# A two-network graph kernel on one core: relations gathered in the last stage, look-ups and comparisons spread over two layers, four slots in the node-row stage, half of a copy beside the counting

## The chip, the core and the metric

The kernel runs on one core of a Trainium2 chip. The time is that of the device, in microseconds (us). TensorE (PE in the rows) multiplies, VectorE (DVE) and ScalarE (ACT) work on tiles in SBUF and PSUM, GpSimd (POOL) issues the indirect DMAs (gathers and scatters of rows by an index), and SyncE (SP) issues the plain ones. Each engine runs its own list of instructions in order and waits on semaphores for the others.

## What is computed

There are 50000 nodes with 256 features and 12500 edges, padded to 100 tiles of 128.

```
h = relu(layernorm(x));  first network, three times:
    e   = relu((h[dst] - h[src]) @ theta.T + h[src] @ phi.T)
    agg = segment_max(e, src), 0 where a node has no edge
    h   = relu((agg - mean(agg)) * rsqrt(var(agg) + eps) * gamma + beta)
x = x + h
h = relu(layernorm(x));  second network:
    m    = clifford(h[src] * rel[edge_type], msg_w, msg_b) * sigmoid(rel[edge_type] @ gate_w + gate_b)
    m   *= max(deg_src[src] * deg_dst[dst], 1) ** -0.5
    x    = x + clifford(h + segment_sum(m, dst), upd_w, upd_b)
```

A Clifford-linear map is a product with a 256 x 256 matrix built from four 64 x 64 blocks. `dst` comes in ascending order, `src` does not.

## The kernel before

The program is a row of seven stages. Between two stages stands a barrier of all engines, so a stage takes as long as its slowest engine and nothing but a running DMA reaches over the border.

- `setup` (to 54 us in the trace) loads indices and weights and writes `rel_table`: 500 rows of 257 numbers, a relation's 256 features and its gate.
- `count_nodes` (to 202 us). VectorE writes one-hot tiles, TensorE counts with them how many edges leave and enter each node, and VectorE makes `table` of it, which SyncE writes to `node_table` (a row of four numbers for each node). Beside that, GpSimd gathers for each of the 100 tiles the 128 rows of `rel_table` that its edges name (`gather_relation`, L420), ScalarE keeps the gate column (L522), and SyncE stores the tile to the array `relations` in edge order (`store_relation`, L426). Eight buffers turn. SyncE writes `node_table` (L532) only behind all 100 stores.
- `rank_and_layer0` (to 697 us). A loop over 50 chunks of 256 edges. GpSimd's turn is: scatter the finished rows of chunk c (two DMAs, L601), copy the indices of chunk c+3, and gather its node rows from `x` (four DMAs, L594). VectorE's turn is: finish chunk c (L667), count equal keys, the statistics of chunk c+2 (L618, which wait for its gathers), place the edges of c+1. ScalarE also issues in each turn one DMA that copies 1000 rows of `x` to the output (L701).
- `first_maxima` (to 841 us) scans the first layer's maxima.
- `layers` (to 1384 us) does layers 1 and 2 (n = 0 and 1 in the loops). The first half of each: ScalarE makes features, TensorE multiplies them (`products`, L1054), VectorE copies a chunk out of PSUM (`copy_rows`, L1105), SyncE stores it to `projected` (L971). GpSimd meanwhile looks up 100 tiles in `node_table` (L991), then waits for the stores and gathers rows of `projected` (L1001), with which the second half (the scans) begins. In layer 1 VectorE also runs `first_in_group` (L1131): for each of the 100 edge tiles it compares the tile's `dst` with the keys of its group of four, over 128, 256, 384 or 512 columns. SyncE loads the keys (`load_keys`, L978), 512 numbers to all partitions, for two chunks at a time into one of two buffers: the load for chunks c+2 and c+3 stands in SyncE's list behind the store of chunk c-1 and needs comparison c-1.
- `last_rows` (to 1605 us), the node-row stage, a loop over 50 chunks. TensorE turns features, VectorE adds them to the row (`add_row`, L1297 to L1303) and makes the scales of the layernorm (`scales`, L1308 and L1309), ScalarE takes the root and normalises (L1232), GpSimd scatters (L1205). SyncE's list is: store chunk c's normalised row (L1191, waits for ScalarE), then load the row of chunk c+4 (L1186, four buffers). At its end VectorE forms the degree scales of all 100 tiles and multiplies them by the gates.
- `nodes_and_messages` (to 2332 us). 98 turns of 512 nodes, each step s of which also carries a share of the messages: 3 chunks in 5 steps (`CHUNK_AT`, chunk j at step 2 + 5j//3), and groups of two chunks (`GROUP_AT`). VectorE multiplies chunk j by its relation (`times_relation`, L1585) three steps ahead of the chunk's step; SyncE loads that relation tile from `relations` (L1383). GpSimd gathers the 100 tiles of `projected` (L1413) as fast as it can, and then scatters the 25 groups with an addition to the output (L1423), each when its sums are ready and the output rows that it adds to have been stored.

`staged` and `steps` write the loops: a pair (a, f) runs f for chunk s + a in step s, in the order of the pairs. Group n's comparisons and sums need chunks 2n and 2n+1.

Of the kernel before, what the change touches and what calls it, by code (L numbers as in the profile page):

```python
# [4 lines left out]
F32 = mybir.dt.float32  # L5
BF16 = mybir.dt.bfloat16
I32 = mybir.dt.int32
ALU = mybir.AluOpType
# [21 lines left out]
COPY = N // CHUNKS  # L30
# [96 lines left out]
def program(nc, x, src, dst, typ, thetas, phis, gammas, betas, rel, msg_w, msg_b, upd_w, upd_b, gate_w, gate_b, out):  # L127
    ctx = ExitStack()
    with ctx:
# [11 lines left out]
        m.relations = dram("relations", (EP, D + 1), F32)  # L141
# [43 lines left out]
        m.scale = m.gates  # L185
# [226 lines left out]
RELS = 8  # L412


def gather_relation(g, m, t, rel, q, turn, rel_in, rel_out, gate_kept):

    if turn > 0:
        g.wait_ge(rel_out[q], turn * 16)
        g.wait_ge(gate_kept, t - RELS + 1)
    g.indirect_dma_start(out=rel[:, q, :], out_offset=None, in_=m.rel_table,  # L420
                         in_offset=bass.IndirectOffsetOnAxis(ap=m.gidx[:, 2, t:t + 1], axis=0)).then_inc(rel_in[q], 16)


def store_relation(sp, m, t, rel, q, turn, rel_in, rel_out):
    sp.wait_ge(rel_in[q], (turn + 1) * 16)
    sp.dma_start(m.relations[t * P:t * P + P, :], rel[:, q, :]).then_inc(rel_out[q], 16)  # L426


def count_nodes(nc, m):
# [11 lines left out]
    rel = sb("rel_c", [P, RELS, D + 1], F32)  # L441
    gate_kept = sem("gate_kept")
    rel_in = [sem(f"rel_in{q}") for q in range(RELS)]
    rel_out = [sem(f"rel_out{q}") for q in range(RELS)]
# [5 lines left out]
    with nc.Block() as block:  # L450
# [62 lines left out]
        @block.gpsimd  # L513
        def _(g):
# [22 lines left out]
def rank_and_layer0(nc, m):  # L537
# [32 lines left out]
    with nc.Block() as block:  # L570
# [102 lines left out]
        def _(a):  # L673
# [26 lines left out]
            def copy_nodes(c, q, turn):  # L700
                a.dma_start(m.out[bass.ds(c * COPY, COPY), :], m.x[bass.ds(c * COPY, COPY), :]).then_inc(m.copied, 16)  # L701
# [222 lines left out]

def layers(nc, m):
# [9 lines left out]
    t2 = sb("t2_l", [P, 8, 2], F32)  # L935
    keys = summed[:, :, :, :].rearrange("p q h e -> p q (h e)")
# [3 lines left out]
    keys_in = [sem(f"keys_in{q}") for q in range(2)]  # L940
    looked_up = sem("looked_up")
    compared = Signal(sem("compared"), 3)
# [5 lines left out]
    by_layer = range(1, L)  # L948
# [13 lines left out]
    with nc.Block() as block:  # L962
        @block.sync
        def _(sp):
            for n, l in enumerate(by_layer):
# [8 lines left out]
                def load_keys(c, q, turn):  # L974

                    if q % 2 == 0:
                        sp.wait_ge(compared.sem, compared.free(c, 3))
                        sp.dma_start(keys[:, q // 2, :], bass.AP(tensor=m.dst_row.tensor, offset=c * CW, ap=[[0, P], [1, GW]]))\  # L978
                          .then_inc(keys_in[q // 2], 16)

                if n == 0:
                    staged(sp, CHUNKS, SLOTS, (2, load_keys), (0, store))
                else:
                    staged(sp, CHUNKS, SLOTS, (0, store))

        @block.gpsimd
        def _(g):
            for n, l in enumerate(by_layer):
                for t in range(TILES):
                    to = (m.src_info, m.dst_info)[n]  # L990
                    g.indirect_dma_start(out=to[:, t, :], out_offset=None, in_=m.node_table,  # L991
                                         in_offset=bass.IndirectOffsetOnAxis(ap=m.gidx[:, n, t:t + 1], axis=0)).then_inc(looked_up, 16)
# [655 lines left out]
```

## Time and profile before

| | us |
|---|---|
| median of 3 runs | 2334.62 (2333.31 to 2337.42) |
| the profiled execution's own time | 2334.49 |
| its span, first to last instruction | 2332.8 |
| TensorE busy | 1737.3 (74%) |
| VectorE busy | 1526.1 (65%) |
| GpSimd busy | 1242.2 (53%) |
| ScalarE busy | 1060.5 (45%) |
| mean granted TensorE clock | 0.884 |

The shares are means over seven stages with different limits. TensorE is busy all the time only in the last stage; the chain of work that ended last is TensorE's there. For the other stages the question is which engine or DMA reaches the stage's end last.

### The profile page before, as it was taken

Reading aid. Unit: us, or ns where it says so; the run is one execution under the profiler, and the core shown is the slowest. Engines: PE = TensorE matmul, PEld = TensorE weight load, DVE = VectorE, ACT = ScalarE, POOL = GpSimd, SP = SyncE. Lnnn points to the kernel's source line nnn. Section 1 sums busy time; section 2 is a strip of 40 time slices with the busy share of each in tenths; the row PEclk is TensorE's granted clock in tenths of the full one; section 3 lists DMA queues with packets and bytes.
Section 4 is the critical chain, followed back from the end, with each engine's and each line's share of the span. In section 5 each row is a group of like instructions: output and inputs, shape, how many; then the busy total and the mean of one; then the engine's idle time right before and its main releaser. Section 6 shows DMA issues by size and latency. Waiting matters only on the chain. (4 is left out here: it accounts for less than half of the span.)

```text
span 2332.8 us, 36961 instructions
## 1 busy us (share of the span) xinstructions
PE 1737.3 (74%) x9170; PEld 1437.1 (62%) x9170; DVE 1526.1 (65%) x4869; ACT 1060.5 (45%) x2845; POOL 1242.2 (53%) x1333
## 2 busy tenths in 40 slices
PE   2733777777755568499887965554999999999995
PEld 1312566666643356377775754453888888888884
DVE  3952666666647867477435766666878787787873
ACT  0112344444425672066814645554555555555552
POOL 0775666666636767776777635455775223222112
PEclk9976899988885579799998988877999999999997
DMA  2885667776666436599346856665887667667563
GB/s 63 189 202 145 233 232 239 249 228 228 234 193 117 108 98 185 99 96 93 107 133 81 93 70 186 190 190 183 292 258 198 199 188 201 187 195 204 180 184 107
DMA packets 227498, 399.87 MB, mean 171 GB/s; under 512 B 56509, under 2 KB 166127, under 8 KB 226587
## 3 DMA queue, kind: packets, MB, share of 16 engines
q1 hardware_dynamic: 160186, 219.64, 30.1%
q0 software_dynamic: 65600, 127.71, 28.8%
q10 hardware_dynamic: 1600, 51.20, 6.1%
q8 instruction: 50, 0.82, 0.1%
q14 instruction: 62, 0.50, 0.1%
HBM read 244.31 MB, written 209.83 MB: 195 GB/s over the span
## 5 line engine op out<-in xcount | busy, mean ns | idle before, releaser
L1423 POOL DMA_INDIRECT out<-big,first_dst x100 | 158.1, 1581 | 430.8 <-issue 310.6
L1490 PE MATMUL banks<-upd,wt 128*128 128x256 f32 x1568 | 371.8, 380 | 0.0
L1490 PEld LDWEIGHTS banks<-upd,wt 128*128 128x128 f32 x1568 | 299.1, 191 | 43.7
L1001 POOL DMA_INDIRECT own_rows<-projected,pidx x200 | 189.0, 945 | 81.7 <-issue 41.7
L991 POOL DMA_INDIRECT meta<-node_table,gidx x200 | 194.9, 974 | 70.3 <-issue 60.6
L1578 DVE TENSOR_TENSOR xs<-banks,xs 128x512 f32<-128x512 f32 x196 | 135.0, 689 | 106.4 <-PE banks L1490 105.9
L1023 ACT ACTIVATE big<-summed_l 128x256 f32 (+1 forms) x200 | 81.5, 409 | 267.5 <-DVE summed_l L1119 267.5
L1435 ACT ACTIVATE h_m<-h_m,nmr_m,rstd_m 128x256 f32<-128x256 f32 x392 | 202.4, 593 | 0.4 <-DVE nmr_m L1573 0.4
L1444 ACT ACTIVATE wt<-banks 128x512 f32<-128x512 f32 x196 | 115.5, 594 | 170.2 <-PE banks L1480 169.8
L1111 DVE TENSOR_TENSOR_SCAN maxima_l<-reset,maxima_l,banks 128x256 f32<-128x256 f32 (+1 forms) x200 | 138.4, 734 | 82.2 <-PE banks L1075 81.3
L1066 PE MATMUL banks<-big,wt 128*128 (+1 forms) x800 | 190.9, 381 | 0.0
L1054 PE MATMUL banks<-wt,big 128*128 128x256 f32 x800 | 179.5, 385 | 10.8 <-DVE own_rows L1105 8.2
L748 PE MATMUL banks<-wt,hT 128*128 128x256 f32 x800 | 187.2, 388 | 0.0
L1054 PEld LDWEIGHTS banks<-wt,big 128*128 128x128 f32 x800 | 151.7, 192 | 38.8 <-issue 14.0
L739 PE MATMUL banks<-ident,h 128*128 128x128 f32 x400 | 70.7, 334 | 134.4 <-ACT h L685 134.3
L1205 POOL DMA_INDIRECT out<-base_x,last_src x100 | 98.4, 984 | 128.2 <-DVE base_x L1298 112.7
L1066 PEld LDWEIGHTS banks<-big,wt 128*128 128x128 f32 x800 | 152.8, 191 | 21.0
L748 PEld LDWEIGHTS banks<-wt,hT 128*128 128x128 f32 x800 | 151.6, 195 | 18.9
L739 PEld LDWEIGHTS banks<-ident,h 128*128 128x128 f32 x400 | 55.6, 170 | 153.9 <-ACT h L685 153.8
L601 POOL DMA_INDIRECT sorted_edges<-row,place x100 | 99.1, 991 | 93.5 <-DVE row L667 68.8
L420 POOL DMA_INDIRECT rel_c<-rel_table,gidx x100 | 96.2, 962 | 88.9 <-POOLq L204 53.4
L618 DVE BATCH_NORM_STATS2 stats<-xd 128x6 f32<-128x256 f32 x100 | 41.8, 418 | 152.3 <-DMA xd<-in_x,gi 152.3
(255 smaller groups left out, 4208.2 us busy)
## 6 DMA issues: line engine op xcount, KB each, us to landing
xs<-out SPq DMA_DIRECT2D x98, 512.0 KB, 4.8
out<-xs SPq DMA_DIRECT2D x98, 512.0 KB, 3.1
out<-in_x ACTq DMA_DIRECT2D x50, 1000.0 KB, 5.6
projected<-own_rows SPq DMA_DIRECT2D x100, 256.0 KB, 2.2
relations<-rel_c SPq DMA_DIRECT2D x100, 128.5 KB
rows_f<-sorted_edges SPq DMA_DIRECT2D x50, 256.0 KB, 2.8
xrow<-sorted_edges SPq DMA_DIRECT2D x50, 256.0 KB
projected<-hrow SPq DMA_DIRECT2D x50, 256.0 KB, 2.2
```

The source lines that it names most:

```text
L739: last = pe.transpose(ps[:, side, kh * CW + u * P:kh * CW + u * P + P], h[:, 2 * side + u, kh * P:kh * P + P], m.ident[:, :])
L748: last = pe.matmul(ps[:, 2, u * D:u * D + D], hT[:, n, u * P:u * P + P], m.wt[:, 0, n // 2, n % 2, :], start=(n == 0), stop=(n == 3))
L991: g.indirect_dma_start(out=to[:, t, :], out_offset=None, in_=m.node_table, in_offset=bass.IndirectOffsetOnAxis(ap=m.gidx[:, n, t:t + 1], a ...
L1001: g.indirect_dma_start(out=rows[:, 2 * q + u, :], out_offset=None, in_=m.projected, in_offset=bass.IndirectOffsetOnAxis(ap=m.pidx[:, 2 * c ...
L1054: last = pe.matmul(ps[:, q, u * D:u * D + D], m.feat[:, kh, at_u:at_u + P], m.wt[:, l, 0, kh, :], start=(kh == 0), stop=(kh == 1))
L1066: last = pe.matmul(ps[:, SLOTS + q, h * CW:h * CW + CW], m.wt[:, l, 1, kh, h * P:h * P + P], m.feat[:, kh, at(c)], start=False, stop=True, ...
L1111: last = v.tensor_tensor_scan(maxima[:, q % 2, h, :], m.reset[:, bass.ds(c * CW, CW)], ps[:, q, h * CW:h * CW + CW], maxima[:, 1 - q % 2, ...
L1423: g.indirect_dma_start(out=m.out, out_offset=bass.IndirectOffsetOnAxis(ap=m.first_dst[:, t:t + 1], axis=0), in_=rows[:, t, :], in_offset=N ...
L1435: last = a.activation(row, row, ACT.Relu, bias=nmr[:, c % 2, n:n + 1], scale=rstd[:, c % 2, n:n + 1])
L1444: a.activation(hT[:, c % 2, 2 * b:2 * b + 2, :], ps[:, b, :].rearrange("p (g k) -> p g k", g=2), ACT.Copy).then_inc(hT_ready, 1)
L1490: last = pe.matmul(ps[:, 2 + b, n * D:n * D + D], hT[:, c % 2, 2 * b + n, kh * P:kh * P + P], m.upd[:, kh, :], start=False, stop=True, ski ...
L1578: v.tensor_tensor(half, ps[:, 2 + b, :].rearrange("p (g k) -> p g k", g=2), half, ALU.add).then_inc(res_ready, 1)
```

## The change

- `count_nodes` gathers and stores no relations any more, and `relations` is gone. ScalarE issues 24 DMAs that copy 1000 rows each of `x` to the output (`EARLY`, `COPY_EARLY`).
- `rank_and_layer0` copies the other 26000 rows, 520 in each of its 50 turns.
- `layers`: GpSimd looks up 80 tiles in layer 1 and 80 in layer 2, instead of 100 and 100. `first_in_group` does one tile per chunk in each layer, instead of two per chunk in layer 1 alone. The keys are loaded in both layers, 25 times each.
- `last_rows`: four slots of `x2` instead of two (`XS`), three of the statistics; `add_row` runs two chunks ahead of `scales` instead of one; features are made three ahead. The scales are formed for the first 60 tiles.
- `nodes_and_messages`: GpSimd gathers per chunk two tiles of `projected`, then two tiles of `rel_table`, then (in the first 20 chunks) looks up two of the 40 tiles that are left. VectorE multiplies by the relation one chunk per step (`mult_step`), after a small product of scale and gate. Message chunks stand one step later. At step 28 VectorE and ScalarE form the scales of the last 40 tiles.

```
-COPY = N // CHUNKS
+EARLY = 24
+COPY_EARLY = 1000
+COPY = (N - EARLY * COPY_EARLY) // CHUNKS
 # count_nodes
-        @block.gpsimd
-            for t in range(TILES):
-                gather_relation(g, m, t, rel, t % RELS, t // RELS, rel_in, rel_out, gate_kept)
         @block.scalar
-            for t in range(TILES):
-                a.wait_ge(rel_in[t % RELS], (t // RELS + 1) * 16)
-                a.activation(m.gates[:, t:t + 1], rel[:, t % RELS, D:D + 1], ACT.Copy).then_inc(gate_kept, 1)
+            for k in range(EARLY):
+                part = slice(k * COPY_EARLY, (k + 1) * COPY_EARLY)
+                a.dma_start(m.out[part, :], m.x[part, :]).then_inc(m.copied, 16)
         @block.sync
-            for t in range(TILES):
-                store_relation(sp, m, t, rel, t % RELS, t // RELS, rel_in, rel_out)
-            for q in range(RELS):
-                sp.wait_ge(rel_out[q], len(range(q, TILES, RELS)) * 16)
             sp.wait_ge(table_ready, 1)
...
+LOOKED = 80
+DST_EARLY = 60
 # layers
+                        ahead_of = (q + 2 * n) % GT
+                        sp.wait_ge(compared[n].sem, compared[n].free(c, 3))
+                        sp.dma_start(keys[:, q // 2, :], bass.AP(tensor=m.dst_row.tensor, offset=c * P + (n * CHUNKS - ahead_of) * P,
+                                                                 ap=[[0, P], [1, GW]])).then_inc(keys_in[n][q // 2], 16)
...
+                    k, u = q // 2, (q + 2 * n) % GT
+                    v.wait_ge(keys_in[n][k], (turn + 1) * 16)
+                    v.scalar_tensor_tensor(junk_k[:, to:to + u * P + P], keys[:, k, 0:u * P + P], m.numbers[:, bass.ds(c + n * CHUNKS, 1), 1],
+                                           first_to[:, GW - P - u * P:GW], ALU.is_equal, ALU.mult,
+                                           accum_out=before[:, bass.ds(c + n * CHUNKS, 1)]).then_inc(compared[n].sem, 1)
+                staged(v, CHUNKS, SLOTS, (0, first_in_group), (0, copy_rows))
...
 # last_rows
-            steps(CHUNKS, (2, features), (0, normalise), (1, root))
+            steps(CHUNKS, (3, features), (1, root), (0, normalise))
-            steps(CHUNKS, (1, add_row), (0, scales))
+            steps(CHUNKS, (2, add_row), (0, scales))
...
 # nodes_and_messages
-            steps(TURNS, (5, load_relations), (4, load), (3, load_keys), (0, store))
+            steps(TURNS, (4, load), (3, load_keys), (0, store))
 # its GpSimd list, behind the two gathers of projected
+                if j >= LD:
+                    g.wait_ge(hr_ready, j - LD + 1)
+                for u in range(2):
+                    t = 2 * j + u
+                    g.indirect_dma_start(out=rel[:, j % LD, u, :], out_offset=None, in_=m.rel_table,
+                                         in_offset=bass.IndirectOffsetOnAxis(ap=m.gidx[:, 2, t:t + 1], axis=0)).then_inc(rel_in[j % LD], 16)
+                for t in range(DST_EARLY + 2 * j, min(DST_EARLY + 2 * j + 2, TILES)):
+                    look_up(g, m, 1, t, looked_up)
...
-    return 2 + 5 * j // 3
+    return 3 + 5 * j // 3
+def mult_step(j):
+    return j - 1
```

How the instructions stand now is shown at three places. GpSimd at the start of the last stage, before; `big` is the message row, `out` the output:

```order
L1413 DMA big<-projected,meta 128x256 x100
L1419 TENSOR_LOAD need
L1419 ISA x2
L1423 DMA out<-big,first_dst 50000x256 x4
```

and now, where `rel_m` is the relation tile and `meta` the looked-up table row:

```order
L1403 DMA big<-projected,meta 128x256 x2
L1409 DMA rel_m<-rel_table,gidx 128x257 x2
L904 DMA meta<-node_table,gidx 128x4 x2
L1403 DMA big<-projected,meta 128x256 x2
L1409 DMA rel_m<-rel_table,gidx 128x257 x2
```

Six DMAs stand for each of the first 20 chunks where there were two, four for each of the other 30, and the first scatter stands behind them all.

VectorE at the start of layer 1's first half, before; `maxima_l` only takes the comparison's unused output, `own_rows` is what is stored:

```order
L1100 COPY c_out<-banks 128x256
L1131 SCALAR_TENSOR_TENSOR maxima_l,before_l<-summed_l,numbers,junk_l 128x128
L1131 SCALAR_TENSOR_TENSOR maxima_l,before_l<-summed_l,numbers,junk_l 128x256
L1105 COPY own_rows<-banks 128x512
L1131 SCALAR_TENSOR_TENSOR maxima_l,before_l<-summed_l,numbers,junk_l 128x384
L1131 SCALAR_TENSOR_TENSOR maxima_l,before_l<-summed_l,numbers,junk_l 128x512
L1105 COPY own_rows<-banks 128x512
```

and now:

```order
L1096 COPY c_out<-banks 128x256
L1125 SCALAR_TENSOR_TENSOR maxima_l,before_l<-summed_l,numbers,junk_l 128x128
L1101 COPY own_rows<-banks 128x512
L1125 SCALAR_TENSOR_TENSOR maxima_l,before_l<-summed_l,numbers,junk_l 128x256
L1101 COPY own_rows<-banks 128x512
L1125 SCALAR_TENSOR_TENSOR maxima_l,before_l<-summed_l,numbers,junk_l 128x384
L1101 COPY own_rows<-banks 128x512
L1125 SCALAR_TENSOR_TENSOR maxima_l,before_l<-summed_l,numbers,junk_l 128x512
L1101 COPY own_rows<-banks 128x512
```

One comparison stands between two copies instead of two; the same pattern, begun at 384 columns, stands in layer 2.

VectorE at the start of the node-row loop, before; `x_5` and `base_x` are the two sums of `add_row`, `nmr_x` ends `scales`:

```order
L1303 BN_AGGR mv_x<-stats_x 128x2 x2
L1297 TENSOR_TENSOR x_5<-banks,xrow 128x512
L1298 TENSOR_TENSOR base_x<-banks,xrow 128x512
L1300 BN_STATS stats_x<-x_5 128x6 x2
L1303 BN_AGGR mv_x<-stats_x 128x2 x2
L1308 RECIPROCAL rstd_x<-std_x 128x2
L1309 SCALAR_TENSOR_TENSOR nmr_x<-mv_x,rstd_x 128x2
```

and now:

```order
L1295 BN_AGGR mv_x<-stats_x 128x2 x2
L1289 TENSOR_TENSOR x_5<-banks,xrow 128x512
L1290 TENSOR_TENSOR base_x<-banks,xrow 128x512
L1292 BN_STATS stats_x<-x_5 128x6 x2
L1295 BN_AGGR mv_x<-stats_x 128x2 x2
L1289 TENSOR_TENSOR x_5<-banks,xrow 128x512
L1290 TENSOR_TENSOR base_x<-banks,xrow 128x512
L1292 BN_STATS stats_x<-x_5 128x6 x2
L1295 BN_AGGR mv_x<-stats_x 128x2 x2
L1302 RECIPROCAL rstd_x<-std_x 128x2
L1303 SCALAR_TENSOR_TENSOR nmr_x<-mv_x,rstd_x 128x2
```

One more `add_row` stands ahead of the first scales, so the scales of chunk c follow the row of chunk c+2. SyncE's list in this loop is as it was: the store of chunk c, then the load of chunk c+4.

## Rows read from the trace of the kernel before

**Rows 1.** Stretches: us, busy PE, PEld, DVE, ACT, POOL; clock, DMA share, GB/s.
```profile
1384.00:1605.00 221.00, 114.60 (x652) 98.76 (x652) 133.58 (x431) 113.98 (x253) 98.39 (x100) 0.78 0.56 171
1605.00:2332.00 727.00, 686.51 (x3648) 599.44 (x3648) 547.61 (x1672) 379.23 (x786) 256.74 (x200) 0.97 0.68 202
```

**Rows 2.** Timeline, end of counting: start, duration, engine, line; SPq issues a DMA.
```profile
150.89 0.61 DVE L487 CAST table<-cntf 128x512 int32<-128x512 f32 x1
...
197.34 0.80 SPq L532 DMA_DIRECT2D node_table<-table  x2
202.28 0.33 SPq L575 DMA_DIRECT2D keys_of_chunk<-keys  x1
```

**Rows 3.** DMA queue of the copy, 205 to 700 us: packets, MB, share.
```profile
q10 hardware_dynamic: 1600, 51.20, 28.7%
```

**Rows 4.** Timeline, ranking stage: its first chunk, then two turns near 400 us.
```profile
207.73 0.96 POOL L594 DMA_INDIRECT xd<-in_x,gi  x1 [0.30 <-issue]
...
210.49 0.43 DVE L618 BATCH_NORM_STATS2 stats<-xd 128x6 f32<-128x256 f32 x1 [7.59 <-DMA xd<-in_x,gi]
...
402.94 1.00 POOL L601 DMA_INDIRECT sorted_edges<-row,place  x1 [1.39 <-DVE row L667]
...
410.24 0.95 POOL L594 DMA_INDIRECT xd<-in_x,gi  x1 [0.30 <-issue]
...
414.92 0.43 DVE L618 BATCH_NORM_STATS2 stats<-xd 128x6 f32<-128x256 f32 x1 [2.54 <-DMA xd<-in_x,gi]
...
419.98 0.74 DVE L667 TENSOR_SCALAR row<-banks 128x256 f32<-128x256 f32 x2
```

**Rows 5.** Timeline, layers 1 and 2: comparisons, copies, load of keys, first gather.
```profile
850.07 0.35 DVE L1131 SCALAR_TENSOR_TENSOR maxima_l<-summed_l,numbers,junk_l 128x128 bf16<-128x128 f32 x1 [4.48 <-DMA summed_l<-dst_row]
...
859.38 0.61 DVE L1131 SCALAR_TENSOR_TENSOR maxima_l<-summed_l,numbers,junk_l 128x384 bf16<-128x384 f32 x1
...
860.59 0.69 DVE L1105 COPY own_rows<-banks 128x512 f32<-128x512 f32 x1
...
862.03 0.37 SPq L978 DMA_DIRECT2D summed_l<-dst_row  x1
...
866.33 0.35 DVE L1131 SCALAR_TENSOR_TENSOR maxima_l<-summed_l,numbers,junk_l 128x128 bf16<-128x128 f32 x1 [1.64 <-DMA summed_l<-dst_row]
...
973.03 0.95 POOL L1001 DMA_INDIRECT own_rows<-projected,pidx  x1 [0.30 <-issue]
...
1130.95 0.69 DVE L1105 COPY own_rows<-banks 128x512 f32<-128x512 f32 x1 [1.03 <-PE banks L1054]
```

**Rows 6.** Instances of two lines: least, median, greatest ns, first and last start.
```profile
L991 POOL DMA_INDIRECT meta<-node_table,gidx x200: 940/944/1468, 842.0 to 1232.0; - x100
...
L1297 DVE TENSOR_TENSOR x<-banks,xrow x50: 691/692/693, 1396.5 to 1590.3; 128x512 f32<-128x512 f32 x50
```

**Rows 7.** Timeline, node-row stage: a row's sum, and the load issued after it.
```profile
1486.59 0.69 DVE L1297 TENSOR_TENSOR x<-banks,xrow 128x512 f32<-128x512 f32 x1 [1.32 <-ACT hrow L1232]
...
1490.78 0.47 SPq L1186 DMA_DIRECT2D xrow<-sorted_edges  x1
```

**Rows 8.** DMA issues of the execution: count, KB each, median us to landing.
```profile
rows_f<-sorted_edges SPq DMA_DIRECT2D x50, 256.0 KB, 2.8
...
rel_c<-rel_table,gidx POOLq DMA_INDIRECT x100, 4.6
```

**Rows 9.** Timeline, last stage: first gather, first and sixth group of scatters, a message.
```profile
1606.35 0.99 POOL L1413 DMA_INDIRECT big<-projected,meta  x1 [11.58 <-POOLq L204]
...
1735.49 1.62 POOL L1423 DMA_INDIRECT out<-big,first_dst  x1 [0.30 <-issue]
...
1759.25 0.86 DVE L1585 SCALAR_TENSOR_TENSOR big<-big,gates,rel_m 128x256 f32<-128x256 f32 x2
...
1802.27 1.55 POOL L1423 DMA_INDIRECT out<-big,first_dst  x1 [7.69 <-issue]
...
2306.05 1.55 POOL L1423 DMA_INDIRECT out<-big,first_dst  x1 [34.80 <-SPq L1405]
```

More of the change, by code:

```diff
@@ L409, in _ @@
             last.then_inc(msg_ps, 1)
[L412 to L426, printed above, removed]
 def count_nodes(nc, m):
@@ L922, in _, with look_up, scales_of @@
             chain(v.tensor_copy(m.pidx[:, :], m.meta[:, :, M_POS].bitcast(I32)))
+LOOKED = 80
+DST_EARLY = 60
+def look_up(g, m, end, t, looked_up):
+    to = (m.src_info, m.dst_info)[end]
+    g.indirect_dma_start(out=to[:, t, :], out_offset=None, in_=m.node_table,
+                         in_offset=bass.IndirectOffsetOnAxis(ap=m.gidx[:, end, t:t + 1], axis=0)).then_inc(looked_up, 16)
+def scales_of(v, m, tiles, degree, chain, degree_ready, root_ready):
+    v.tensor_copy(degree[:, 0, tiles], m.src_info[:, tiles, 2])
+    chain(v.tensor_copy(degree[:, 1, tiles], m.dst_info[:, tiles, 1]))
+    chain(v.tensor_tensor(degree[:, 2, tiles], degree[:, 0, tiles], degree[:, 1, tiles], ALU.mult))
+    v.tensor_scalar(degree[:, 0, tiles], degree[:, 2, tiles], 1.0, None, ALU.max).then_inc(degree_ready, 1)
+    v.wait_ge(root_ready, 1)
+    chain(v.reciprocal(m.scale[:, tiles], degree[:, 1, tiles]))
 def layers(nc, m):
@@ L935, in layers @@
     t2 = sb("t2_l", [P, 8, 2], F32)
+    by_layer = range(1, L)
     keys = summed[:, :, :, :].rearrange("p q h e -> p q (h e)")
@@ L988, in _ @@
             for n, l in enumerate(by_layer):
[L989 to L992, printed above, removed]
+                if n == 0:
+                    for t in range(LOOKED):
+                        look_up(g, m, 0, t, looked_up)
+                else:
+                    for t in range(LOOKED, TILES):
+                        look_up(g, m, 0, t, looked_up)
+                    for t in range(DST_EARLY):
+                        look_up(g, m, 1, t, looked_up)
                 g.wait_ge(cout_done, l * 16)
@@ L1089, in _ @@
                 v.sem_inc(sum_ready[n].sem, sum_ready[n].ahead)
-                if n == 0:
-                    v.sem_inc(compared.sem, compared.ahead)
-                    v.memset(first_to[:, 0:GW - P], 1.0)
-                    chain(v.tensor_copy(first_to[:, GW - P:GW], m.earlier[:, 0, 0:P]))
+                v.sem_inc(compared[n].sem, compared[n].ahead)
+                if n > 0:
+                    v.wait_ge(squared[n - 1].sem, squared[n - 1].done(CHUNKS - 1))
+                v.memset(first_to[:, 0:GW - P], 1.0)
+                chain(v.tensor_copy(first_to[:, GW - P:GW], m.earlier[:, 0, 0:P]))
                 for h in range(2):
@@ L1263, in turn @@
                 last.then_inc(x_ps, 1)
-            steps(CHUNKS, (1, turn))
+            steps(CHUNKS, (0, turn))
         @block.vector
@@ L1591, in plus_bias @@
                     t = 2 * j + u
-                    last = v.scalar_tensor_tensor(rows[:, t, :], m.msgb[:, :], m.scale[:, t:t + 1], ps[:, 5, u * D:u * D + D], ALU.mult, ALU.add)
+                    last = v.scalar_tensor_tensor(rows[:, t, :], m.msgb[:, :], m.gates[:, t:t + 1], ps[:, 5, u * D:u * D + D], ALU.mult, ALU.add)
                 last.then_inc(msg_ready, 1)
```

121 lines of the change are left out of this document (50 added, 71 removed).

## The prediction

> **What bounds the kernel now.** Barriers cut the program into stages, so I ask of each stage what reaches its end last, and add up. I read the page's busy shares and the chain of waits first: the chain names only TensorE, and only for the last stage. Then the busy times by stretch [rows 1]: there TensorE works 686.5 of 727 us at a clock of 0.97; in the node-row stage no engine works more than 134 of 221 us, so latencies set it. Then the timeline at each border.
>
> The counting stage ends at 202.3 us, though VectorE has the table ready at 151.5: the write of the table stands behind 100 stores of relations [rows 2]. The ranking stage turns on a loop of two turns: VectorE's finish, GpSimd's scatters and gathers, the gathers' landing, the statistics, the next finish but one. GpSimd's scatter at 402.94 follows a finish that ended 0.87 before; the finish but one after it ends at 420.72: 18.7 us, or 9.33 a turn. Of the 18.7, 4.68 are the last gather's landing (410.24 to 414.92), where the stage's first chunk, without a copy beside it, shows 2.76 [rows 4]. In each layer's first half GpSimd's 100 look-ups end last: the first gather of rows follows the last look-up by no more than the 0.30 between any two DMAs (973.03 in layer 1) [rows 5].
>
> **Counting stage: -45.5 us.** The 100 gathers, stores and gate copies go. What is late next is the table: ready at 151.5, and from the table's write to the next stage's start the trace shows 4.94 us (197.34 to 202.28) [rows 2]. So the stage ends at 156.5 instead of 202.3: -45.8, and I leave 0.3 for the new issues. The 24 copies hide if they are through by then. The copy's queue took 28.7% of 495 us for 1600 packets [rows 3], so 142 us of all 16 engines; 24 of 50 are 68 us. Begun at 57 they end near 125. Should they not, the table's write shares its engines with them, as the last gather does with a copy in rows 4, for some 2 us; bounds -43 and -46.
>
> The Trainium skill's page "DMA: Bandwidth & Descriptors" (Specifications) puts the memory limit of one core at about 358 GB/s. Counting read and write of each byte, 24.6 MB would by that rule need an estimated 137 us and run to 194; this case's queue row moved a byte in and out at about twice that pace, so I let the row decide and keep the rule as a rival.
>
> **Ranking stage: -30 us.** The copy's DMA falls from 1000 to 520 rows. The copy's own engine time falls from 2.84 us a turn (142/50) to 1.48. It lies over the gathers, whose last landing is 1.92 us longer than without it (4.68 against 2.76). If that delay falls to about 0.6, because a copy half as long is through before the last gather's rows move, the loop loses 1.3 us per two turns: 0.65 x 48 = 31, taken as 30. Bounds: no earlier landing gives 0. At best GpSimd's own turn binds, 402.94 to 411.18 and 0.30 more, 8.54 us [rows 4], so 9.33 - 8.54 = 0.79 x 48 = 38. I stand near the upper end since half the copy more than covers what delayed the last gather.
>
> **Layers 1 and 2: -33 us.** The look-ups of layer 1 go from 842.0 to 973.03, 1.31 us each; in layer 2 the last begins at 1232.0 and they take 0.95 + 0.30. The median is 944 ns and the longest 1468 [rows 5, 6]: in layer 1 some are slowed while VectorE compares. With half the comparisons beside them I take 1.28, so 80 end at 944.5; layer 2's end 25 us earlier, at 1208. What is late next is the stores, and these hang on the keys. A load of keys lands 4.3 us after its issue (862.03 to 866.33); it is issued 0.75 us after the copy that ends the last pair on its buffer (861.28) [rows 5]. So four chunks cost 0.75 + 4.3 + the larger pair's work. A pair of chunks was four comparisons; now it is at most those of 384 and 512 columns and two copies: 1.21 + 2 x 0.65 = 2.5 (859.38 to 861.28 holds the two comparisons and one copy). Together 7.55 us for four chunks, 1.89 a chunk, above TensorE's 1.72 (a copy of 0.69 and 1.03 of wait) [rows 5]. From the first comparison at 850.07 on: 12 x 7.55 = 90.6, the last pair 2.5, the last store about 2.5: 945.6, and 973.0 - 945.6 = 27.4. In layer 2 the first comparison can come about 1.2 us after the copy at 1130.95 [rows 5]; the same sum ends at 1227.7, 5.6 before 1233.3. The new comparisons themselves hide on VectorE under TensorE; what costs is the keys' loads, now in both layers. Bounds: if only TensorE and the look-ups bind, the gathers start at 944 and 1217: -29 and -16, -45 in all. A landing of 4.7 costs 12 x 0.4 more in each, -23.
>
> By the same page ("Anatomy of one DMA") a DMA takes about 2.0 us and its bytes at 436 GB/s, an estimated 2.6 us for the keys' 256 KB. With that, four chunks would cost 5.9 us and TensorE would bind: the -45 above, a rival below. The row says 4.3, and I go by it.
>
> **Node-row stage: -15 us.** Now 3.95 us a chunk (1396.5 to 1590.3 over 49) [rows 6]; VectorE needs 2.6 of it, GpSimd 2.57. Four slots take ScalarE's normalising out of VectorE's way, which would give -60. But SyncE's list is unchanged: the load of chunk c+4 waits behind the store of chunk c, that is behind its scales, and these now stand one `add_row` later. In the trace the load goes out 4.19 us after the sum that precedes its scales (1486.59 to 1490.78) [rows 7]; that sum was chunk c+1's, now it is chunk c+2's. Its landing is not shown; the like load in another stage has 2.8 [rows 8], and I take 3.0 beside the scatters. So row c+4 can be added 4.19 + 3.0 + 0.1 = 7.3 us after row c+2: 3.65 a chunk, 0.3 x 48 = 14.5, and a shorter tail (60 tiles' scales) 0.5. Bounds: landing 2.2 (the stage's own stores) gives 3.25, -34; landing 4.0 gives 4.15, +10.
>
> **Last stage: +8 us.** TensorE has the same instructions and is full; anything that holds it adds. GpSimd now spends on each of the first 20 chunks six DMAs at 0.95 to 0.99 and 0.30 [rows 5, 9]: 7.6 us. Chunk j's relations land at 1606.35 + 3.8 (three DMAs ahead of it) + 4.6 + 7.6 j = 1614.7 + 7.6 j [rows 8, 9]; for j = 20, at 1766.7. VectorE wants them in step 19, which stands at 1759.25 before [rows 9] and about 2.5 earlier with messages one step later: 1756.8. So it waits until it is 9.9 us late. Some 2.5 us of that TensorE does not feel, since it needs `results` only a good half step later: +7.4. From chunk 20 on four DMAs, 5.1 us, are faster than a step (about 7). The late scales add 0.5, the 50 small products (0.2 us each, on an engine busy 75%) nothing. If landings take 3.0 and the slack is 4: +4; if they take 7 and VectorE gets tight: +20. The scatters begin only when the gathers end, at about step 47, 1965 us. Six groups stood behind one another at 13.4 us (1735.49 to 1802.27 is five) [rows 9]; group 22 then starts at 1965 + 22 x 13.4 = 2260, and the group after it only at 2306 anyway, waiting for the output's stores. So this costs nothing while the pace stays under 15.
>
> **The sum.** 45.5 + 30 + 33 + 15 - 8 = 115.5; 2334.5 (the profiled execution's own time, 0.1 from the median) - 115.5 = 2219.
>
> **Rivals.** (a) The keys do not bind, as the page's rule has it: -45 for -33, 2207. For it: the copies need only 1.72 us a chunk from TensorE; against: VectorE waits 1.64 us for the keys even at the slower pace [rows 5]. Chance 0.12. (b) The node rows' load lands in time for a pace of 2.7: -60 for -15, 2174. It needs a landing of about 1.1 us, which no row has. With part of it (a load that lands in 2.2), 2200. Chance 0.15 for 2170 to 2200. (c) The copy's gain is only moved: early copies run at the rule's pace into the ranking stage, or half a copy delays the last gather as a whole one does: 2219 + 30 = 2249, at most. For it: the gathers still share every engine with the copy; against: rows 3. Chance 0.15. (d) Slower than before: GpSimd sets the pace of the last stage's first half. It would have to add 115 us over 49 chunks, so a chunk at 7.1 + 2.5 = 9.6 us, 1.6 us for each of six DMAs, or 2.4 for four. The scatters with an addition do take 1.55 + 0.3 [rows 9], the gathers 1.29. From 1.6 a DMA on, it decides; at 1.8, 2345. Chance 0.01. A mild form, landings of 7 us or more, gives 2240 to 2265: 0.07. My forecast, 2200 to 2240: 0.50.
>
> **How the numbers follow.** The range takes in the forecast, (a), most of (b), (c) and most of the mild (d): 2175 to 2260. A change of 0.2% is about what a measurement here can tell. All cases but (d) are faster by far more: faster 0.98, within 0.01, slower 0.01.
>
> **What would show it.** Right: the ranking stage starts at 157; in layer 1 the first gather of `projected` comes 103 to 105 us into the stage and VectorE still waits for `dst_row`; `add_row` comes every 3.6 us and waits for `xrow`, not for ScalarE; in the last stage VectorE waits for `rel_m` until step 20, TensorE idles some 8 us more, the last scatter stays where the last store puts it. Wrong: a copy still running at 157, an `add_row` every 2.7 us, or scatters that end the program.

## The result and the profile after

The changed kernel takes 2246.06 us (median of 4 runs, 2244.89 to 2247.23) where the kernel before takes 2334.17: a ratio of 0.962, with a 95% interval of 0.9603 to 0.9637. It is faster by 88 us. The forecast was 2219 with a range of 2175 to 2260: the side and the range held, but 27 us of the gain did not come. The profiled execution took 2244.99 us, span 2243.3; it is 89.5 us below the profiled one of before.

SyncE's first DMA of each stage marks its start (in the table; for counting it is the start of the trace). Timeline of SyncE, kernel after: start, duration, issuing line, count.

```profile
147.32 0.80 SPq L503 DMA_DIRECT2D node_table<-table  x2
152.73 425.37 SPq L546 DMA_DIRECT2D keys_of_chunk<-keys  x50
614.05 0.38 SPq L782 DMA_DIRECT2D meta<-sorted_edges  x1
...
761.94 0.36 SPq L960 DMA_DIRECT2D projected<-c_out  x1
...
1019.52 0.34 SPq L960 DMA_DIRECT2D projected<-c_out  x1
```

The node-row stage begins so at 1275.62 and the last at 1495.58. The same marks of the kernel before give this table (us):

| stage | starts, before | starts, after | length before | after | change | forecast |
|---|---|---|---|---|---|---|
| setup and counting | 0 | 0 | 202.3 | 152.7 | -49.5 | -45.5 |
| ranking | 202.28 | 152.73 | 495.4 | 461.3 | -34.1 | -30 |
| first maxima | 697.65 | 614.05 | 148.0 | 147.9 | -0.1 | 0 |
| layer 1 | 845.61 | 761.94 | 281.5 | 257.6 | -23.9 | -27.4 |
| layer 2 | 1127.12 | 1019.52 | 257.1 | 256.1 | -1.0 | -5.6 |
| node rows | 1384.23 | 1275.62 | 221.4 | 220.0 | -1.4 | -15 |
| last stage | 1605.64 | 1495.58 | 727.2 | 747.7 | +20.5 | +8 |
| sum | | | | | -89.5 | -115.5 |

**Counting.** The table is written at 147.32 and the next stage starts 5.4 us later (4.9 in [rows 2]). The early copies are through long before: from 132 to 134 us the DMA engines' share is 0.02 and from 134 to 147, until the table is written, 0.00. Busy times by stretch, kernel after (columns as in [rows 1]; the last three are clock, DMA share, GB/s; the 0.16 of the last stretch is the table's write):

```profile
57.00:120.00 63.00, 50.66 (x320) 25.18 (x320) 62.83 (x321) 0.00 (x0) 0.00 (x0) 0.97 0.99 325
120.00:135.00 15.00, 11.97 (x78) 5.96 (x79) 15.00 (x78) 0.00 (x0) 0.00 (x0) 1.00 0.82 274
135.00:152.00 17.00, 2.21 (x14) 1.72 (x12) 9.52 (x19) 0.00 (x0) 0.00 (x0) 0.61 0.16 62
```

**Ranking.** Long stretches now run at GpSimd's own pace: scatter to scatter 8.5 us, each 0.30 behind the DMA ahead of it, where it waited 1.39 for VectorE in [rows 4]. Timeline of GpSimd:

```profile
339.05 0.95 POOL L565 DMA_INDIRECT xd<-in_x,gi  x1 [0.30 <-issue]
340.30 1.00 POOL L572 DMA_INDIRECT sorted_edges<-row,place  x1 [0.30 <-issue]
...
348.82 1.00 POOL L572 DMA_INDIRECT sorted_edges<-row,place  x1 [0.30 <-issue]
```

VectorE's waits for the gathers over the whole stage, before and after (us, times, longest), fall by 35.3 us, which is what the stage gained:

```profile
DVE stats L618 <- DMA xd<-in_x,gi: 152.3, 49, 7.6
...
DVE stats L589 <- DMA xd<-in_x,gi: 117.0, 49, 7.9
```

**Layers.** Waits in the first halves of layers 1 (762 to 866 us) and 2 (1019.5 to 1124): who waited for what, us, times, longest.

```profile
DVE maxima_l L1125 <- DMA summed_l<-dst_row: 43.3, 20, 4.8
...
POOL own_rows L996 <- DMA projected<-own_rows: 3.7, 1, 3.7
...
DVE maxima_l L1125 <- DMA summed_l<-dst_row: 43.8, 22, 4.4
POOL own_rows L996 <- DMA projected<-own_rows: 20.3, 1, 20.3
```

VectorE waits for the keys in both layers, and GpSimd has done its look-ups and waits 3.7 and 20.3 us for the last store. A load of keys and the comparison that waited for it (timeline, to be set beside [rows 5]):

```profile
771.87 0.37 SPq L972 DMA_DIRECT2D summed_l<-dst_row  x1
...
776.88 0.62 DVE L1125 SCALAR_TENSOR_TENSOR maxima_l<-summed_l,numbers,junk_l 128x384 bf16<-128x384 f32 x1 [1.09 <-DMA summed_l<-dst_row]
...
1123.23 0.94 POOL L996 DMA_INDIRECT own_rows<-projected,pidx  x1 [20.33 <-DMA projected<-own_rows]
```

The comparison starts 5.0 us after the issue here, and 4.7 us after it at the loads before and behind this one, for 4.3 in [rows 5]. Over all comparisons that waited for their keys it is 4.0 to 5.2 us, median 4.6; before the change 4.1 to 4.8, median 4.4. Four chunks take 7.7 us in layer 1 and 7.8 in layer 2 (first to 49th comparison, over 12). The first gather of `projected` comes 102.5 and 103.7 us into the layers, for 127.4 and 106.2 before.

**Node rows.** Timeline of a row's sum, the load issued behind the store that follows it, and the sum that waits for that load:

```profile
1389.37 0.69 DVE L1289 TENSOR_TENSOR x<-banks,xrow 128x512 f32<-128x512 f32 x1 [2.59 <-DMA xrow<-sorted_edges]
...
1393.55 0.47 SPq L1178 DMA_DIRECT2D xrow<-sorted_edges  x1
...
1397.31 0.69 DVE L1289 TENSOR_TENSOR x<-banks,xrow 128x512 f32<-128x512 f32 x1 [2.71 <-DMA xrow<-sorted_edges]
```

4.18 us to the issue, as [rows 7] had it (4.19), then 3.76 to the sum that waits for the row: 7.94 us for two chunks. (The profile's median from issue to landing is 3.6 us for these loads, 2.9 to 5.1.) What VectorE waited for before this sum, in all (us, times), before and after:

```profile
  ACT hrow L1232: 44.9, 34
  PE banks L1261: 24.9, 15
...
  DMA xrow<-sorted_edges: 48.1, 21
  PE banks L1253: 19.5, 7
```

VectorE no longer waits for ScalarE's `hrow`, but for `xrow`, and a smaller part of the time still for TensorE.

**Last stage.** The waits of VectorE and of TensorE in it, and GpSimd's 24th group of scatters, the line that answers to the last of [rows 9]:

```profile
DVE gates L1585 <- DMA rel_m<-rel_table,gidx: 20.0, 15, 3.0
...
PE banks L1513 <- DVE big L1595: 8.3, 5, 3.7
```

```profile
2216.25 1.55 POOL L1421 DMA_INDIRECT out<-big,first_dst  x1 [34.80 <-SPq L1395]
```

VectorE waits 20 us for relation tiles, none of which stood in the trace before. The scatters have caught up: the group waits 34.80 us for the stores of the output, to the hundredth what it waited before. Counted from its start, and by SyncE's stores, the stage is 13.2 us behind the one of before at step 20, 14.0 at step 50, 17.1 at step 80 and 20.3 at step 90.

### The profile page after: what moved, and what is told of

Same layout as the page of the kernel before. It is cut to its first block and busy times, and to the rows that moved or that the text cites. A ratio compares the mean times of both kernels' runs of the same rounds, so it can differ in the third digit from the quotient of the medians.

```text
span 2243.3 us, 36842 instructions
## 1 busy us (share of the span) xinstructions
PE 1743.7 (78%) x9170; PEld 1442.8 (64%) x9170; DVE 1523.9 (68%) x4925; ACT 1038.7 (46%) x2746; POOL 1248.9 (56%) x1333
## 5 line engine op out<-in xcount | busy, mean ns | idle before, releaser
L1049 PEld LDWEIGHTS banks<-wt,big 128*128 128x128 f32 x800 | 152.8, 193 | 40.4 <-issue 15.5
L1197 POOL DMA_INDIRECT out<-base_x,last_src x100 | 98.4, 984 | 127.4 <-DVE base_x L1290 102.8
L1484 PE MATMUL banks<-ident,h_m 128*128 128x128 f32 x784 | 120.3, 277 | 32.9 <-ACT h_m L1433 32.9
L1409 POOL DMA_INDIRECT rel_m<-rel_table,gidx x100 | 96.2, 962 | 73.1 <-DVE big L1588 50.9
L1562 DVE BATCH_NORM_STATS2 stats_m<-h_m 128x6 f32<-128x256 f32 x392 | 136.8, 412 | 0.1
```

The costliest lines, as they stand in the source:

```text
L1049: last = pe.matmul(ps[:, q, u * D:u * D + D], m.feat[:, kh, at_u:at_u + P], m.wt[:, l, 0, kh, :], start=(kh == 0), stop=(kh == 1))
L1484: last = pe.transpose(ps[:, b, n * D + kh * P:n * D + kh * P + P], h[:, c % 3, 2 * b + n, kh * P:kh * P + P], m.ident[:, :])
L1562: last = v.bn_stats(stats[:, n, :], h[:, c % 3, n, :])
```

## The experiments

They ran on three chips, where the kernel before takes 2315 to 2322 us. On the first ran the variants with the load alone moved, with later multiplications, with four key buffers and without early copy; on the third the two further edits of the combined version and both together; the others on the second, and there alone the changed kernel was run again. So whole times are compared with care, and each variant goes stage by stage: a barrier ends each stage, and the stages that a variant leaves alone are its control. Over all these runs an unchanged stage takes 152.2 to 153.1 us (counting), 460.9 to 466.3 (ranking), 251.1 to 254.6 (either layer), 217.3 to 220.7 (node rows) and 747.0 to 748.9 (last stage). The layers of the first result, 257.6 and 256.1, are longer than any of these; why is not known. The reference:

> The changed kernel itself, as the reference for the runs beside it, on the chip that they use. Both theories: 0.962 of the time before; if this chip runs the layers some 8 us faster, as the four earlier variants did against the first profile, 2236 to 2242 us.

Measured: 2239.33 us, 0.9664 (0.9647 to 0.9681). Its stages in the profiled execution (span 2238.2): counting to 152.8, ranking 464.0, first maxima 148.0, layers 252.1 and 253.1, node rows 220.4, last stage 747.9.

**What sets the node-row stage.** One number in SyncE's list:

```
-            steps(CHUNKS, (3, load), (0, store))
+            steps(CHUNKS, (4, load), (0, store))
```

> The changed kernel, with one number changed in SyncE's list of the node-row stage: the row of chunk c+4 is loaded ahead of the store of chunk c, not behind it. Theory A: the pace of 3.92 us a chunk is the issue 4.18 us after the sum of row c+2 plus a landing of 3.76, over two chunks. The same path then spans three chunks, 2.65 us, about what VectorE needs (2.6), so 2.65 to 2.9 a chunk and a node-row stage of 160 to 170 us for 220: the whole in 2188 to 2196 us for 2246. Rival B: the pace is the way of x2 through the normalising (four slots bring nothing since another wait has the same length): 3.5 a chunk or more, 2226 or more.

Measured: 2214.5 us, 0.9559 (0.9533 to 0.9586). The node-row stage takes 192.4 us, 28 less, at 3.36 us a chunk: the load was the bound, but the gain is half of what theory A said, and the pace is below rival B's 3.5. VectorE now waits for TensorE before its sums (44 times, 40.0 us), for `xrow` once. What binds next is seen in the timeline of this variant:

```profile
1382.31 0.69 DVE L1289 TENSOR_TENSOR x<-banks,xrow 128x512 f32<-128x512 f32 x1 [0.37 <-PE banks L1253]
...
1384.75 0.16 DVE L1303 SCALAR_TENSOR_TENSOR nmr_x<-mv_x,rstd_x 128x2 f32<-128x2 f32 x1
...
1384.95 1.09 ACT L1224 ACTIVATE hrow<-x,nmr_x,rstd_x 128x256 f32<-128x256 f32 x2 [0.71 <-DVE nmr_x L1303]
...
1385.94 1.08 ACT L1212 ACTIVATE big<-big,coef 128x256 f32<-128x256 f32 x2
...
1387.07 0.66 PE L1246 MATMUL banks<-ident,big 128*128 128x128 f32 x4 [1.21 <-ACT big L1212]
...
1388.87 0.69 DVE L1289 TENSOR_TENSOR x<-banks,xrow 128x512 f32<-128x512 f32 x1 [0.37 <-PE banks L1253]
```

Row c+2 is summed (first line); the scales and the normalising of chunk c follow; behind it on ScalarE stand the features of chunk c+4 (L1212), which TensorE needs for row c+4: 6.56 us over two chunks. (TensorE's granted clock is higher too, 0.92 from 1290 to 1440 us for 0.84 in the changed kernel from 1300 to 1480; what that gives was not separated.) So the features were moved too:

```
-            steps(CHUNKS, (3, load), (0, store))
+            steps(CHUNKS, (4, load), (0, store))
...
-            steps(CHUNKS, (3, features), (1, root), (0, normalise))
+            steps(CHUNKS, (5, features), (1, root), (0, normalise))
```

> The changed kernel with the load ahead of the store and ScalarE's features five chunks ahead for three. Theory A: what binds with the load alone moved (3.36 us a chunk) is the way sum of row c+2, scales, normalising, features c+4 behind it on ScalarE, TensorE's turn, sum of row c+4: 6.6 us over two chunks. With features early, VectorE (2.6) or GpSimd (2.57) binds: 2.65 to 2.8 a chunk, a node-row stage of 158 to 166 us, 54 to 60 below the changed kernel. Rival B: TensorE's turns or the scatters bind near 3.3: no gain over 28 us.

Measured: 2182.81 us, 0.9413 (0.9397 to 0.9428); the node-row stage 161.5 us, 2.73 a chunk. Theory A holds. The third variant has the load and the features moved too, and takes the four slots, and the orders of instructions that came with them, away again:

```
     LD = 4
-    XS = 4
+    XS = 2
...
-            steps(CHUNKS, (3, load), (0, store))
+            steps(CHUNKS, (4, load), (0, store))
...
-            steps(CHUNKS, (3, features), (1, root), (0, normalise))
+            steps(CHUNKS, (5, features), (0, normalise), (1, root))
...
-            steps(CHUNKS, (2, add_row), (0, scales))
+            steps(CHUNKS, (1, add_row), (0, scales))
```

> As load_feat, but with two slots of x2, add_row one chunk ahead of the scales, and ScalarE's order, as before the change. Theory A: with two slots row c+2 waits until chunk c is normalised, which stands behind the sum of row c+1: 3.9 to 4.0 us a chunk, as before the change, whatever the loads do: the node-row stage at 217 to 222 us. So four slots are worth 1.2 us a chunk, once the load is out of the way. Rival B: the slots are of no matter and the load's place is all: 2.7 to 3.0 a chunk here too.

Measured: 2238.01 us, 0.9657 (0.9641 to 0.9673); the stage 218.9 us, 3.91 a chunk. Theory A holds here too. The sums of the two variants, first with four slots and then with two: instances (least, median, greatest ns; first and last start) and what they waited for.

```profile
L1289 DVE TENSOR_TENSOR x<-banks,xrow x50: 658/692/693, 1284.7 to 1418.6; 128x512 f32<-128x512 f32 x50
its engine sat idle before it (us, times) until:
  DMA xrow<-sorted_edges: 5.1, 5
```

```profile
L1289 DVE TENSOR_TENSOR x<-banks,xrow x50: 669/692/693, 1279.0 to 1470.4; 128x512 f32<-128x512 f32 x50
its engine sat idle before it (us, times) until:
  ACT hrow L1224: 57.3, 43
```

Two slots hold the stage at 3.91 even with the loads early; with four slots the late load holds it at 3.92. The change removed the one bound and, with `add_row` a chunk further ahead of `scales`, made the other as long.

**What the last stage waits for.** In the changed kernel VectorE multiplies chunk j in step j-1, though the chunk's message products stand in step 3 + 5j//3. Here it does so two steps later:

```
 def mult_step(j):
-    return j - 1
+    return j + 1
...
-MULT_AT = {s: [j for j in range(CHUNKS) if mult_step(j) == s] for s in range(-1, CHUNKS)}
+MULT_AT = {s: [j for j in range(CHUNKS) if mult_step(j) == s] for s in range(-1, CHUNKS + 2)}
```

> The changed kernel, with VectorE multiplying chunk j by its relation in step j+1 of the last stage for step j-1. Theory A: the 20 us that VectorE waits for relation tiles in the first 20 steps hold TensorE up by 11 to 13 us. Two steps later every tile has landed: no wait for them, the last stage 735 to 738 us for 747.7, the whole 2234 to 2237. Rival B: TensorE is held by the traffic of the six DMAs a chunk (later rows, slower copies), and the order on VectorE is of no matter: the last stage at 745 or more, the whole 2243 or more.

Measured: 2227.21 us, 0.961 (0.9587 to 0.9633); the last stage 735.1 us for 747.9 (747.0 to 748.9 in the variants beside it, on the same chip). Theory A's stage time holds; its whole, 2234 to 2237, was set from the slower first result. VectorE's waits in its first 190 us:

```profile
DVE xs L1580 <- PE banks L1494: 15.9, 14, 2.0
DVE h_m L1558 <- DMA xs<-out: 12.5, 1, 12.5
DVE rstd_m L1574 <- ACT std_m L1446: 9.8, 27, 0.4
```

No wait for `rel_m` is left, and by the stores the stage stands 0.5 us behind the kernel before at step 20, where the changed kernel stood 13.1 behind (13.2 in the first result). So nearly the whole loss up to there was VectorE waiting in its list for tiles that nobody needed yet. About 8 us stay: 3.8 come between steps 20 and 80, and 3.9 between 80 and 85, where the last messages now stand; step 90 is 7.5 behind.

**What sets the layers.** Four key buffers for two. To make room, `crow` and `c_out` lie in other tiles that are free at that time. The lines that load the keys:

```
-                        sp.wait_ge(compared[n].sem, compared[n].free(c, 3))
-                        sp.dma_start(keys[:, q // 2, :], ...)
+                        sp.wait_ge(compared[n].sem, compared[n].free(c, 7))
+                        sp.dma_start(keys_of[q // 2], ...)
...
-                staged(sp, CHUNKS, SLOTS, (2, load_keys), (0, store))
+                staged(sp, CHUNKS, 2 * SLOTS, (6, load_keys), (0, store))
```

> The changed kernel, with four key buffers for two in the layers, loaded six chunks ahead. Theory A: the keys' landing sets the first halves. Freed of it, the look-ups bind in layer 1 (the first gather 99 us into the layer for 102.6) and TensorE in layer 2 (90 to 94 for 103.7): 13 to 17 us less, the whole 2229 to 2233. Rival B: stores or copies take as long whatever the keys do: within 4 us of 2246.

Measured: 2223.19 us, 0.9585 (0.9561 to 0.9609). GpSimd's first gather of each layer in this variant:

```profile
864.04 0.94 POOL L998 DMA_INDIRECT own_rows<-projected,pidx  x1 [0.30 <-issue]
...
1106.57 0.94 POOL L998 DMA_INDIRECT own_rows<-projected,pidx  x1 [9.41 <-DMA projected<-own_rows]
```

The layers begin at 766.61 and 1015.02, so the first gathers come after 97.4 and 91.6 us: in layer 1 the look-ups bind (0.30 behind the last), in layer 2 the stores, at TensorE's pace. The layers take 248.4 and 240.7 us for 252.1 and 253.1, 16 less, as theory A has it (13 to 17); its whole, 2229 to 2233, is missed by the difference between the chips.

**What the smaller copy is worth.**

```
-EARLY = 24
+EARLY = 0
```

> The changed kernel, with no copy beside the counting: all 50000 rows in the 50 turns of the ranking stage, 1000 each, as before the change. Theory A: the 34 us that the ranking stage lost come from the smaller copy alone: the stage at 493 to 496 us for 461.3, the counting as long as now (to 152.7), the whole 2278 to 2281. Rival B: part of the ranking stage's gain has another source, or the copy beside the counting costs time there: the whole 2265 or less.

Measured: 2268.64 us, 0.9792 (0.9767 to 0.9817).

```profile
152.74 455.29 SPq L546 DMA_DIRECT2D keys_of_chunk<-keys  x50
646.45 0.38 SPq L782 DMA_DIRECT2D meta<-sorted_edges  x1
```

The ranking stage takes 493.7 us, 27 to 33 more than the other variants on that chip with the smaller copy (464.0 in the reference), and counting ends where it did: the early copy costs nothing there, and the ranking stage's gain is the copy's. The stage lies in theory A's range; the whole lies between the two theories, since A's was set from the slower first result.

**All of it together**, with the look-ups spread anew (75 in layer 1, 87 in layer 2, 38 in the last stage):

> The changed kernel with the load ahead of the store, features five chunks ahead, relations multiplied two steps later, four key buffers, and look-ups 75 in layer 1, 87 in layer 2, 38 in the last stage. Theory A (each stage's gain stands by itself behind the barriers): 57 + 12 + 17 + 5 = 91 us below the changed kernel. Rival B: a faster stage hands less to the next (copies not through, a slower clock): below 75.

Measured: 2145.13 us, 0.9254 (0.9233 to 0.9274), 94 us below the changed kernel on the same chip. The layers take 480.7 us together for 505.2, the node rows 160.5 and the last stage 736.5. The gains add, as theory A said. Two further edits on this version, alone and together:

```
-EARLY = 24
+EARLY = 32
```

> The combined kernel with 32000 rows copied beside the counting for 24000, and 360 for 520 in each turn of the ranking stage. Theory A: the ranking stage still waits for gathers behind the copy (8.81 us a turn, GpSimd's own list 8.54): 4 to 10 us less there; the early copy, at the rate of the first 24 DMAs (63 us at full use), is through at about 152, so the counting stage grows by 0 to 3: 2140 to 2145 less 1 to 9. Rival B: what is left of the wait has nothing to do with the copy's size: the ranking stage within 2 us of 463, and the whole the same or longer.

```
-    return 3 + 5 * j // 3
+    return 2 + 5 * j // 3
-    return j + 1
+    return j
```

> The combined kernel with message chunks one step earlier again, as before the change, and the relations multiplied in step j. Theory A: of the 9 us by which its last stage is still longer than before the change, 3 to 4 arise in steps 80 to 88, since the last messages stand one step later, and 1.5 come back at the start: 2 to 4 us less, and the relations still land in time. Rival B: the shift only moves work; within 1 us, or longer if VectorE waits for relation tiles again.

> Both edits together. Theory A: the gains add, 3 to 12 us below the combined kernel. Rival B: within 2 us of it.

Measured: 2158.5 us, 0.9293 (0.9277 to 0.9308), with 32 early copies; 2149.91, 0.9254 (0.9238 to 0.9269), with earlier messages; 2157.79, 0.9297 (0.9282 to 0.9313), with both. The combined version itself has 0.9254 on its chip, so nothing of the earlier messages shows in the whole. The last stage takes 735.1 and 734.7 us with them, 737.1 without on the same chip: 2.0 and 2.4 less, the lower edge of theory A, but VectorE waits for `rel_m` again (7.6 us with the messages alone moved), which theory A had ruled out. By the stores the stage loses 1.1 us between steps 80 and 85 for 3.9, and some 2 us more before step 80. The larger early copy misses theory A on both points and is rival B's case. The ranking stage stays at 464.1, for 464.0 beside it on the same chip, so what it still waits for is not the copy's size. And the counting stage grows by 10 us for 0 to 3. With both edits neither theory holds, since they rested on a gain of the larger copy. SyncE's timeline with 32 copies, and the DMA engines' stretch before:

```profile
147.40 1.07 SPq L503 DMA_DIRECT2D node_table<-table  x2
162.94 427.96 SPq L546 DMA_DIRECT2D keys_of_chunk<-keys  x50
```

```profile
135.00:152.00 17.00, 2.27 (x14) 1.77 (x14) 9.60 (x20) 0.00 (x0) 0.00 (x0) 0.60 0.96 314
```

The table's write takes 15.5 us from issue to the next stage, where it took 5.4, beside copies that still fill the engines (share 0.96).

**Why the table is ready 4.2 us earlier.** The table was written out with VectorE's last cast, which ended at 151.5 before and at 147.3 after. The last run puts the gathers of relations back beside the counting:

```
+        @block.gpsimd
+        def _(g):
+            for t in range(TILES):
+                if t >= 8:
+                    g.wait_ge(rel_in[t % 8], (t // 8) * 16)
+                g.indirect_dma_start(out=rel_c[:, t % 8, :], ..., in_=m.rel_table, ...)
...
```

> The changed kernel with the 100 gathers of relation tiles put back beside the counting (nothing uses them; no stores, no gate copies). Theory A: it was GpSimd's gathers that made VectorE's one-hot tiles slow (309 to 311 ns before the change, 295 to 297 now), so that the table was ready 4.5 us later: with them back 307 ns or more, and the table ready at 151 or later. The stage then lasts until the last gather has landed, at 186 to 198 us, and the whole 2272 to 2285. Rival B: it was the stores and the traffic beside them: one-hot tiles within 3 ns of 296, the table ready by 148.

Measured: 2331.84 us, 1.0068 (1.0046 to 1.0091): within 1% of the kernel before, and longer than it. The table is written at 147.8, which is rival B's mark, though not its proof: the one-hot tiles take 284 to 287 ns, outside the ranges of both theories, and two profiles of the changed kernel differ by more (270 and 297) with the table written at 147.4 and 147.3. Nor is the test a clean one, since only some 30 of the 100 gathers ran by 150 us, where the kernel before had run some 70. The rest of the forecast missed: the stage lasts until 249.5, not 186 to 198. GpSimd's timeline, and the start of the next stage:

```profile
66.31 0.96 POOL L500 DMA_INDIRECT rel_c<-rel_table,gidx  x1 [0.30 <-issue]
68.76 0.95 POOL L500 DMA_INDIRECT rel_c<-rel_table,gidx  x1 [1.49 <-DMA rel_c<-rel_table,gidx]
73.70 0.95 POOL L500 DMA_INDIRECT rel_c<-rel_table,gidx  x1 [3.99 <-DMA rel_c<-rel_table,gidx]
...
129.89 0.95 POOL L500 DMA_INDIRECT rel_c<-rel_table,gidx  x1 [5.58 <-DMA rel_c<-rel_table,gidx]
...
249.47 0.81 SPq L558 DMA_DIRECT2D keys_of_chunk<-keys  x2
```

A gather lands after up to 40.8 us (median 2.8 over the stage); the lines show GpSimd waiting for a landing before each gather while the copies run. Which of the removed parts had slowed VectorE, the stores or so many gathers, stays open.

## Why the prediction was right, and where its terms were off

- **Counting, -45.5 for -49.5: right.** The end of the stage is the table's write, and the copy hides. The early copies are through by 132 us, 7 behind the 125 of the queue's row. The estimate by the Trainium skill's page "DMA: Bandwidth & Descriptors" (Specifications), which put read and written bytes together against 358 GB/s, had 194. The 325 and 274 GB/s of the rows, over 63 and 15 us, make 24.6 MB, so they count each copied byte once. What was missed is that VectorE has the table 4.2 us earlier with the relations gone; why stays open. The price given for copies that are not through, 2 us, was far too low: eight more of them cost 10.
- **Ranking, -30 for -34.1: right**, and shown by the variant without early copy (27 to 33 more). The 4 us beyond the forecast are no more than this stage differs between runs. Half of the copy removes all of the gathers' delay that the copy's size can: 360 rows gain nothing over 520. Rival (c), a gain only moved, is out.
- **Layers, -33 for -24.9: mechanism right, sizes off.** The keys bind, in both layers, as four buffers showed. The first halves gave 24.9 and 2.4 us for 27.4 and 5.6. The term at fault is the cycle of four chunks, 7.55 us, with 4.3 for the landing: it was 7.7 and 7.8, with a median of 4.6. That is 2 to 3 us a layer. Why a load lands later than before is open. The other 2.4 us that are missing lie in the second halves, 1.0 and 1.4 us longer than before, which the forecast took as unchanged; no run separated them. The forecast also contradicts itself here: its sum puts the first gather 100.0 us into layer 1, its signs put it at 103 to 105; it came at 102.5. Rival (a) is out. The estimate of 2.6 us by the Trainium skill's page "DMA: Bandwidth & Descriptors" ("Anatomy of one DMA") is not what this kernel's rows show; that section is written for DMAs that GpSimd issues, and SyncE issues the keys'. The look-ups were not the bound, as forecast.
- **Node rows, -15 for -1.4: mechanism right, landing mis-sized.** The issue 4.18 us after the sum stood in the forecast as 4.19. The landing was put at 3.0 from a like load in another stage, with 0.1 to the sum, and the two are 3.76: (4.18 + 3.76) / 2 = 3.97 a chunk for 3.65, and 3.95 before. That the other stage's 2.8 was a median taken beside fewer scatters is a likely reason and was not tried. So four slots alone brought 1.4 us. Rival (b) had the right place but not the right way: its -60 is there to be had with the load and the features moved (2.73 a chunk), not by a faster landing.
- **Last stage, +8 for +20.5: mechanism right, lateness mis-sized.** VectorE did wait for `rel_m`, 20 us in 15 waits, up to step 20 or so. The first failed term is "9.9 us late" for chunk 20. GpSimd needed 7.8 us a chunk for 7.6, so that chunk's second gather of relations went out 160.0 us into the stage for 156.5 (at 1655.62), and it took 5.9 us to the multiplication (at 1661.56) for 4.6. That is 14.8 us late by the forecast's own mark; TensorE was 13.2 behind at step 20, so its slack was 1.6, near the 2.5. The variant with later multiplications gave the 13 us back. The second failed term is the price of nothing for all that comes after step 20, which was 7 us: 3 to 4 between steps 20 and 80, left unexplained (3.1 of it from step 50 to 80, where the scatters follow one another without a pause, but no run separated that), and 3 to 4 behind step 80. Of these the earlier messages took 2.8 away, but lost most of it before, so the one step later costs about 2 us in all.
- **Rival (d)** did not come: the scatters reached the group that waits for the last stores in time, as the 34.80 us show. Its condition was also priced wrongly: 1.6 us for each of six DMAs would hold for 49 chunks, and six stand in the first 20 only.

The 2219 missed by 26 us on the profiled executions, and 2246 lies 14 us inside the range's upper end. The errors cancel only in part, and that part is luck: three terms were too hopeful (8 + 13.6 + 12.5 us) and two too cautious (4.0 + 4.1), which makes the 26 us between -115.5 and -89.5.

## What to carry to other kernels

When a buffer is added to take one wait away, write down every other path of the loop in "issues between, over how many chunks": here the slots' path (3.9 us a chunk) and the load's path were equal, so removing the first alone gave 1.4 us, and removing both and the features' gave 59. An engine that works in order must not be given an early step whose input comes late: multiplying two steps later was 12.8 us faster in the last stage, with the same instructions. A landing time belongs to the load's own neighbours; between two stages the same 256 KB took medians of 2.8 and 3.6 us, and where a pace rests on it the higher one should be the forecast.

## What the hardware showed

- Copies from memory to memory, 24 at once with 1000 rows each, move 325 GB/s, counted once, and fill the DMA engines (share 0.99). Other DMAs beside such copies took longer: a gather up to 40.8 us for some 2.8, a table write 15.5 us for 5.4, from the issue to the next stage. Beside counting the copies were harmless with the relations' gathers gone; with these put back the stage lasted until 249.5 us for 152.8, and the kernel had lost its whole gain (1.0068).
- In the ranking stage the delay of the gathers by the copy is not in proportion: 1000 rows a turn cost about 30 us over the stage against 520, but 520 cost nothing against 360 (464.0 and 464.1 us on one chip).
